# Four changes in a five-stage graph kernel: the experts' first product turned, list rows picked by TensorE, dense maxima placed between shares, rows normalised at the end of the convolutions

## What was changed

1. In the attention loops the indirect DMA of list rows is gone. The edge terms are read back as 68 rows of 96 edges by three plain transfers, and a one-hot matrix (made once for both loops, kept in DRAM) picks them in one float32 product into PSUM, where VectorE reads 96 in place of 128 edges.

```diff
-                        e.wait_ge(*high_out[b % 2].at(16 * (b // 2 + 1)))
-                        if b >= 2:
-                            e.wait_ge(*listed_out.at(b - 1))
-                        e.indirect_dma_start(lls[b % 2][:, :, :].rearrange("p e c -> p (e c)"), None,
-                                             k.LISTS[b % 2],
-                                             indirect(k.lists[:, b:b + 1])).then_inc(*ll_in[b % 2].by(16))
...
+                if loops:
+                    for g, ts in enumerate(GROUPS):
+                        e.wait_ge(*hot_rows_made.at(g + 1))
+                        e.dma_start(k.PICK[:, ts[0] * P:(ts[-1] + 1) * P],
+                                    hot_rows[:, 0:len(ts) * P]).then_inc(*picks_out.by(16))
                 for b in range(T):
                     x = b % 2
                     e.wait_ge(*sl_made.at(b + 1))
+                    e.dma_start(k.LIN[x][0:ROWS * LINE].rearrange("(p c) -> p c", p=128),
+                                sls[x][:, :, :].rearrange("p w c -> p (w c)")).then_inc(*lin_out[x].by(16))
                     if b >= 2:
-                        e.wait_ge(*ll_in[x].at(16 * (b // 2)))
-                    lin = k.LIN[x].rearrange("p c -> (p c)")
-                    e.dma_start(k.LIN[x], sls[x][:, :, :].rearrange("p w c -> p (w c)")).then_inc(*lin_out[x].by(16))
+                        e.wait_ge(*picked.at(b - 1))
+                    if loops:
+                        e.wait_ge(*picks_out.at(16 * (b // 4 + 1)))
+                    e.dma_start(picks[x][:, :], k.PICK[:, b * P:b * P + P]).then_inc(*rows_in[x].by(16))
                     e.wait_ge(*lin_out[x].at(16 * (b // 2 + 1)))
-                    e.dma_start(k.LISTS[x][:, 0:320],
-                                lin.rearrange("(r c) -> r c", c=320)).then_inc(*low_out[x].by(16))
-                    e.dma_start(k.LISTS[x][0:2 * W - 1, 320:640],
-                                lin[320:2 * W * 320].rearrange("(r c) -> r c", c=320)).then_inc(*high_out[x].by(16))
+                    for n in range(3):
+                        e.dma_start(rows[x][:, n * LINE:n * LINE + LINE],
+                                    k.LIN[x][n * LINE:n * LINE + ROWS * LINE].rearrange(
+                                        "(r c) -> r c", c=LINE)).then_inc(*rows_in[x].by(16))
+                    e.wait_ge(*rows_in[x].at(64 * (b // 2 + 1)))
+                    e.sem_inc(rows_token.sem, 1)
                     if b + 4 < T:
...
-                    ll, ds = lls[b % 2], dms[b % 2]
+                    ll, ds = k.PS[0:P, 4, 0:LIST].rearrange("p (e c) -> p e c", c=5), dms[b % 2]
                     d, s4 = SD[:, b, 4:8], SD[:, b, 0:4]
-                    e.wait_ge(*ll_in[b % 2].at(16 * (b // 2 + 1)))
+                    e.wait_ge(*picked.at(b + 1))
...
-                                    off[:, :].unsqueeze(1).broadcast_to([P, 4, 128]),
...
+                def row_numbers(g):
+                    n = len(GROUPS[g]) * P
+                    e.wait_ge(*numbers_spread.at(g + 1))
+                    if g > 0:
+                        e.wait_ge(*picks_out.at(16 * g))
+                    e.tensor_scalar(hot_rows[:, 0:n], k.PS[0:ROWS, 5 + 2 * (g % 2), 0:n], part[0:ROWS, 0:1], None,
+                                    ALU.is_equal).then_inc(*hot_rows_made.by())
...
+                        m = e.matmul(k.PS[0:ROWS, 5 + 2 * (g % 2), x * P:x * P + P],
+                                     k.lists[:, t:t + 1].broadcast_to([P, ROWS]), k.ident[0:P, 0:P], start=True,
+                                     stop=True)
...
+                def pick(u, times):
+                    e.wait_ge(rows_token.sem, 1).then_inc(rows_token.sem, -1)
+                    e.wait_ge(terms_token.sem, 1).then_inc(terms_token.sem, -1)
+                    e.matmul(k.PS[0:P, 4, 0:LIST], picks[u % 2][:, :], rows[u % 2][:, :], start=True,
+                             stop=True).then_inc(*picked.by(1, times))
...
+                    if turning:
+                        pick(u + 1, times)
                     add_up(u, times)
```

```diff
+    SLOTS = [0, 7, 0, 7]
...
+    def sync(self, e):
+        for x in range(2):
+            self.load(e, x, self.early)
...
+                def load_masks(bs):
+                    for b in bs:
                         if b >= 3:
                             e.wait_ge(*neg_used.at(b - 2))
                         two_starts(e, negs[b % 3][:, :], k.NEG[b], neg_in[b % 3])
...
-                    for b in range(T):
-                        e.wait_ge(*neg_in[b % 3].at(32 * (b // 3 + 1)))
-                        if b >= 2:
-                            e.wait_ge(*neg_used.at(b - 1))
-                        e.tensor_tensor_reduce(out=junk[b % 2][:, :], in0=SR[:, :], in1=negs[b % 3][:, :], scale=1.0,
-                                               scalar=-HUGE, op0=ALU.subtract, op1=ALU.max,
-                                               accum_out=M[:, b:b + 1]).then_inc(*neg_used.by())
...
+                load_masks(range(0, 16))
+                e.wait_ge(*masked.at(T))
+                counts.load(e, 2, ads_in[0])
+                load_masks(range(16, 22))
+                e.wait_ge(*masked.at(2 * T))
+                counts.load(e, 3, ads_in[1])
+                load_masks(range(22, T))
...
+                        m = e.matmul(k.PS[0:P, n % 8, x * P:x * P + P], (sc, c1)[v][:, t:t + 1].broadcast_to([P, P]),
+                                     k.ident[0:P, 0:P], start=True, stop=True)
+                    m.then_inc(*rows_full.by())
...
                         lo, n = span(x)
-                        w = work[(u - 3) % 9]
+                        w = work[(u - 3) % 7]
                         e.wait_ge(*added.at(u - 2))
                         e.activation(w[:, 0:n], w[:, 0:n], ACT.Exp, bias=s2[:, j:j + 1]).then_inc(*exped.by())
...
+                def maximum(b):
+                    e.wait_ge(*neg_in[b % 3].at(32 * (b // 3 + 1)))
+                    e.tensor_tensor_reduce(out=negs[b % 3][:, :], in0=SR, in1=negs[b % 3][:, :], scale=1.0,
+                                           scalar=-HUGE, op0=ALU.subtract, op1=ALU.max,
+                                           accum_out=M[:, b:b + 1]).then_inc(*neg_used.by())
...
+                e.wait_ge(*rows_read.at(7))
+                for b in SETS[0]:
+                    maximum(b)
+                maxima_terms(0)
...
+                        w = work[u % 7]
+                        if j == 0:
+                            e.wait_ge(*half_read.at(2 * x + 2))
                         e.wait_ge(*relued.at(u + 1))
-                        e.tensor_tensor(w[:, 0:n], w[:, 0:n], R2[:, lo:lo + n], ALU.add).then_inc(*added.by())
+                        e.tensor_tensor(w[:, 0:n], w[:, 0:n], R2[x % 2][:, 0:n], ALU.add).then_inc(*added.by())
+                        if x > 0 and j == 5:
+                            finish(x - 1)
...
-                        e.scalar_tensor_tensor(v, v, CAP, counts(x, j), ALU.min, ALU.mult).then_inc(*masked.by())
-                        if j == T - 1:
-                            e.wait_ge(*multiplied.at(T * (x + 1)))
...
+                        if x < 3 and j in (1, 4, 7, 10, 13, 16):
+                            maximum(SETS[x + 1][j // 3])
+                        if x < 3 and j == 17:
+                            maxima_terms(x + 1)
+                finish(3)
```

```diff
+                if not more:
+                    e.wait_ge(*self.finished.now())
+                    self.end.vector_tile(e, t)
...
                      bias=self.k.epsc[0:P, :]).then_inc(*self.root.by())
+    def vector_tile(self, e, t):
+        e.bn_stats(self.st[:, t, :], self.src[:, t, :]).then_inc(*self.stats.by())
+        e.wait_ge(*self.stats.at(3 * t + 1))
+        e.bn_aggr(self.mv[:, t, :], self.st[:, t, :]).then_inc(*self.stats.by())
+        e.wait_ge(*self.root.at(t + 1))
+        e.reciprocal(self.rs[:, t, 1:2], self.rs[:, t, 0:1]).then_inc(*self.stats.by())
+        e.wait_ge(*self.stats.at(3 * t + 3))
+        e.tensor_scalar(self.dst[:, t, :], self.src[:, t, :], self.mv[:, t, 0:1], self.rs[:, t, 1:2],
+                        ALU.subtract, ALU.mult).then_inc(*self.normed.by())
...
+            first = None if made else LayerNorm(k, c, k.X, XN)
+            turned = Transposed(k, XN, XT, first.normed if first else None)
```

```diff
+    def sync(self, e, b2):
         e.dma_start(self.consts[:, :, :], self.CC.rearrange("(e p) w -> p e w", p=128)).then_inc(*self.con_in.by(16))
-        e.dma_start(self.b2s[:, :], b2).then_inc(*self.b2_in.by(16))
+        e.dma_start(self.b2s[:, :, :].rearrange("p e n -> p (e n)"),
+                    broadcast_row(b2.rearrange("e n -> (e n)"), 128)).then_inc(*self.b2_in.by(16))
         for x in range(8):
             e.dma_start(self.w1[:, x, :, :],
                         self.W1[x].rearrange("(k p) n -> p k n", p=128)).then_inc(*self.w1_in.by(16))
-        self.scalar_w2(e, range(4 if self.hid == 1024 else 8))
...
```

(151 more changed lines are left out.)

416 lines of the change are left out of this document (202 added, 214 removed).

## The program it belongs to

```python
edge_index = stack([src, dst])
x = x + L0_gnn(layernorm(x))   # 4-head attention over the edges and self loops, elu, + input
x = x + L0_ffn(layernorm(x))   # mixture, 8 experts, 2 chosen, hidden 256, residual
x = x + L1_gnn(layernorm(x))   # 4-head attention, relu, then 1-head attention of width 256
x = x + L1_ffn(layernorm(x))   # a gated recurrence over the rows
x = x + L2_gnn(layernorm(x))   # 3 graph convolutions
x = x + L2_ffn(layernorm(x))   # mixture, hidden 1024, expert input normalised again
x = x + L3_gnn(layernorm(x))   # 1 graph convolution
x = x + L3_ffn(layernorm(x))   # mixture, hidden 512
...
def attention(h, src, dst):
    e = leaky_relu(a_s[src] + a_d[dst], 0.2)
    p = exp(e - segment_max(e, dst)[dst])
    return segment_sum(p * h[src], dst) / (segment_sum(p, dst) + 1e-16)
def expert(t, W1, b1, W2, b2):
    return gelu(t @ W1 + b1) @ W2 + b2
```

## Where the time went without the edit

| stretch (us) | stage | PE | DVE | ACT | POOL | PE clock |
|---|---|---|---|---|---|---|
| 480 to 560 | first attention loop | 58.42 | 70.06 | 35.36 | 60.80 | 0.77 |
| 880 to 960 | mixture, hidden 256 | 74.97 | 43.81 | 19.88 | 60.18 | 0.98 |
| 1440 to 1520 | second attention loop | 57.15 | 62.76 | 34.39 | 62.63 | 0.79 |
| 1920 to 2000 | dense attention, its maxima | 0.76 | 62.14 | 6.66 | 0.00 | 0.50 |
| 2080 to 2160 | dense attention, its shares | 67.73 | 53.41 | 43.36 | 0.00 | 0.94 |
| 2480 to 2560 | recurrence | 72.33 | 61.17 | 53.05 | 0.00 | 1.00 |
| 4000 to 4080 | mixture, hidden 1024 | 80.00 | 25.50 | 21.72 | 19.75 | 1.00 |
| 4720 to 4800 | mixture, hidden 512 | 80.00 | 32.24 | 21.67 | 38.13 | 1.00 |

### One profiled run, no edit

The page is one execution under the profiler, slowest core; times in us unless marked ns, Lnnn a source line. Parts: engine busy times, 40 slices in busy tenths (PEclk is TensorE's granted clock), DMA queues, the critical chain, the costliest instruction groups (busy, mean ns, idle before and its releaser), DMA issues. The chain is left out here.

```text
span 4936.4 us, 65636 instructions
## 1 busy us (share of the span) xinstructions
PE 3680.8 (75%) x22326; PEld 3067.1 (62%) x22326; DVE 2855.7 (58%) x7818; ACT 1611.2 (33%) x4225; POOL 1367.7 (28%) x1316
## 2 busy tenths in 40 slices
PE   3666674863666660797999999799994899957696
PEld 2455553752555550576688888689994566757564
DVE  6788885554777746666477777742215333351544
ACT  1334341211434330563466666521100222220121
POOL 6777751717777710000000000000000222100242
PEclk8777775976777775898999999999996999979797
DMA  5454542334454528210000000044443111144113
GB/s 150 130 143 137 149 118 77 95 97 114 135 151 135 149 77 228 64 39 14 1 1 1 1 1 1 19 121 114 121 116 130 64 34 34 46 123 131 62 65 107
DMA packets 196898, 431.02 MB, mean 87 GB/s; under 512 B 59162, under 2 KB 124766, under 8 KB 196197
## 3 DMA queue, kind: packets, MB, share of 16 engines
q1 hardware_dynamic: 98026, 207.26, 15.2%
q0 software_dynamic: 72128, 180.10, 13.1%
q10 hardware_dynamic: 26418, 39.62, 2.6%
HBM read 343.24 MB, written 87.82 MB: 87 GB/s over the span
## 5 line engine op out<-in xcount | busy, mean ns | idle before, releaser
L787 POOL DMA_INDIRECT sb<-features,sb x850 | 899.4, 1058 | 262.1 <-issue 255.7
L1807 PE MATMUL ps<-sb 128*128 128x125 f32 x5400 | 690.1, 284 | 73.8 <-DVE sb L1866 73.0
L1807 PEld LDWEIGHTS ps<-sb 128*128 128x128 f32 x5400 | 638.0, 192 | 125.9 <-DVE sb L1866 115.1
L2092 PE MATMUL ps<-sb 125*125 125x256 f16 x5000 | 570.0, 275 | 15.8 <-DVE sb L2190 15.8
L2092 PEld LDWEIGHTS ps<-sb 125*125 125x125 f16 x5000 | 557.5, 138 | 21.0 <-issue 16.0
L135 POOL IOTA sb<- 128x56 f32 (+9 forms) x30 | 5.4, 215 | 1684.5 <-POOLq L1549 1623.5
L1833 ACT ACTIVATE sb<-ps 128x125 f32<-128x125 f32 x1350 | 359.8, 276 | 257.1 <-PE ps L1807 256.9
L2824 ACT ACTIVATE sb<-ps,sb 128x128 f32<-128x128 f32 x784 | 220.4, 376 | 605.3 <-PE ps L2749 603.7
L1051 PE MATMUL ps<-sb 128*125 128x260 f32 x1700 | 387.8, 387 | 38.0 <-PEq L1049 37.5
L1051 PEld LDWEIGHTS ps<-sb 128*125 128x125 f32 x1700 | 317.4, 189 | 107.7 <-issue 56.4
L2739 PE MATMUL ps<-sb 128*128 x896 | 373.8, 550 | 5.7 <-DVE sb L2797 1.7
(11 more groups left out here) (317 smaller groups left out, 5653.6 us busy)
## 6 DMA issues: line engine op xcount, KB each, us to landing
sb<-adj SPq DMA_DIRECT2D x112, 683.6 KB
neg<-sb SPq DMA_DIRECT2D x25, 683.6 KB
adj<-sb SPq DMA_DIRECT2D x25, 683.6 KB
sb<-neg SPq DMA_DIRECT2D x25, 683.6 KB
sb<-rows_y SPq DMA_DIRECT2D x30, 560.0 KB
sb<-in_L_ffn_W ACTq DMA_DIRECT2D x16, 1024.0 KB, 14.3
sb<-features,sb POOLq DMA_INDIRECT x850, 2.9
sb<-adj ACTq DMA_DIRECT2D x13, 683.6 KB
```

The costliest lines, as they stand in the source:

```text
L787: e.indirect_dma_start(hgs[i % 4][:, w, :], None, k.HR, indirect(ids[i % 3][:, w:w + 1])).then_inc(*hg_in[i % 4].by(16))
L1807: return e.matmul(k.PS[:, b, 0:NC], V[:, y, row, :], self.old_h(n)[:, y, :], start=False, stop=y == 1, skip_group_check=True)
L2092: m = e.matmul(self.k.PS[0:P, v % 2, 0:D], self.ads[v % self.RING][:, j * P:j * P + P], part[:, j, :], start=j == 0 and x == 0, stop=j == ...
```

## Measured

The edit saved 8.3% of the run time.

The changed kernel took 4524.55 us (median of 4 runs, 4522.22 to 4526.74) where the kernel before took 4931.93 us beside it: a ratio of 0.9174, 95% interval 0.9158 to 0.919. That is 407 us less.

A forecast was written before the change was run, and what follows sets the result against it. The prediction took the kernel as a chain of stages, each term counting where its stage is bound; -75 -135 -38 -74 -36 = -358 us gave 4572 us, predicted as 4575 us, range 4490 to 4670.

The forecast's parts named there:

- five stretches: Whole kernel: attention loops -75 us, dense attention -135, mixture slots -38, ahead of the slots -74, mixture ends -36.
- Dense attention: Dense stage: -123 us from first issue to first product, -12 us from smaller bubbles between shares; together -135 us.
- Attention loops: Both attention loops, 50 blocks: without the list gather each block falls by about 2 us; -75 us in all.
- The first half: Attention loops: GpSimd issues without a pause; each list gather takes 1.66 us and 0.30 us of issue.
- The deduction: Attention loops: making the one-hot rows and waits for the longer path through DRAM reduce the gain to 75 us.
- Slots of the mixtures: Mixture slots: -31 us for hidden 1024, -7 for hidden 512, 0 for hidden 256; together -38 us.
- the price of a record of the turned product: Mixture slots, hidden 1024: 32 records at the recurrence's 0.127 us make the first product 4.1 us for 3.6.
- The feared other side: Mixtures: 0.19 us weight load beside 0.105 streaming per record loses about 464 us, ending at 5070; chance of slower 0.03.
- Ahead of the slots: Mixture starts: early normalisation and ScalarE freed from weight loads give -74 us over three mixtures.
- The split: Ahead of the slots: 33 us off the second mixture, as much off the third, 8 us off the first.
- Ends of the mixtures: After the last slot: the bias product goes three times, fetching then bounds the tails; -12 us each, -36 us.

## Afterwards

### Why the prediction was right, and where its terms were off

The prediction said 4575 us, with 4490 to 4670 as its range; measured were 4524.55 us. Its direction holds, and each of the five stretches that it named became shorter. Its sum was 358 us where 407 were gained, and it comes this near in part because errors go both ways: three terms were too small, by 27, 26 and 28 us, and two too large, by 12 and 17.

**The main cause.** The kernel is a chain of stages, and the change takes work and waits out of five places of it. The largest is the dense attention, 123 of the 411 us of span: its maxima no longer stand ahead of the first product but beside TensorE, and the counts arrive during the stage before. With all 25 maxima ahead of the first product again the kernel took 46.7 us more (4571.21), and with the counts loaded in the dense stage again 28.6 us more (4553.16). Of the other four, the loops hang on the gathers of GpSimd, the slots on the transposes, and the way to the first slot on ScalarE's starts of weights and on the normalisation; runs show each of these, below. The ends of the mixtures were read from the timelines alone.

**Dense attention, 135 us forecast, 123 measured.** The forecast had the first product 40 us after the stage's first issue; it came after 50.6 us, where it had come after 163.4. The first maximum started after 13.2 us in place of 48.8, the maxima took 23.4 in place of 91.0, and from the last of them to the first product passed 14.0 in place of 23.5. In this last stretch the share's terms are now spread by TensorE, where they went through DRAM. With the counts loaded late the first maximum started after 28.6 us. That the rest of its gain is the way of the rows through DRAM is not shown, as it was not tried alone. The bubbles between the shares shrank by 10 us, where 12 were forecast. VectorE is at 69.68 of 80 us there beside TensorE's 73.54, so little more fits in.

**Attention loops, 75 us forecast, 102 measured.** The step was that GpSimd gathers without a pause, so that each of 50 blocks loses the 1.66 us of the list gather and its 0.30 us of issue, 98 us, less 23 for the one-hot rows and the longer path. The first half holds: with an 18th gather of rows that nothing reads added to each block the kernel took 59.5 us more, 1.19 us a block, and GpSimd still waited for nothing. The deduction is the part that missed. From the first to the last row gather the two loops lost 82 us. The list gathers had 48 us there in the first loop and 36 in the second, where one takes 1.24 us and not 1.66. The row gathers became longer in the first loop, from 1.040 to 1.073 us each, and shorter in the second, from 1.075 to 1.048, which nearly cancels; why they changed stays open. Another 20 us came from the ends of the loops, which the forecast left out: the last list gather had started only 18.22 and 16.16 us after the row gather before it. This was read from the timelines and not tried alone.

**Slots of the mixtures, 38 us forecast, 64 measured.** The step that failed was the price of a record of the turned product: 0.127 us, taken from the recurrence's 72.33 us for 568 records. That figure holds the ends of its groups: 24 records there take 3.06 us, though 19 of them in a row start every 0.112 us. In the mixture 32 records in a row start every 0.112 us too and take 3.57 us, where 4.1 were forecast. The old product took 3.44 us in the same measure, and the transposes 0.87 and not their busy time of 1.04. So in a slot with hidden 1024 the 0.87 us of transposes go and the product grows by 0.14, 7.98 to 7.25 us; with hidden 512 it went from 4.10 to 3.73. With the old product put back alone the kernel took 4583.46 us, 58.9 more. The 7 us for hidden 512 do not follow from the forecast's own prices either: half of 0.55 us in each of 56 slots is 15, and 22 came. That hidden 256 gains nothing, since GpSimd's two transfers a slot bind it, was right (1.3 us).

A weight load's record lasts 192 ns, and both loads and product records start every 112 ns, so the loads run beside the products. By the Trainium skill, "TensorE: Matmul & The Clock Gate", "Step-by-step: what each phase is for", TensorE pulls a weight load ahead of running products; the trace agrees. The feared other side, a load of 0.19 us on top of each record's streaming, did not happen. Its 0.105 us of streaming stands in no row; the old product shows 0.107 us for 128 columns.

**Ahead of the slots, 74 us forecast, 57.5 measured.** The step was that ScalarE is held by the weight starts and that the normalisation moves under the convolution. Both are so, and the queue is the larger half: with the weights back on ScalarE's queue the kernel took 59.8 us more (4584.39), with the normalisation back at the mixture's start 27.7 us more (4552.22). The two add to more than 57.5. With the weights on ScalarE and the normalisation early, 101.6 and 100.7 us pass to the first slot gather of the second and third mixture; the old kernel had 111.5 and 93.7, nearly the same together. So the early normalisation is worth little while the starts hold ScalarE. The likely reason is that the two overlapped in the old kernel, where VectorE waited 20.93 us for its root; both put back together was not tried. The split was off: 33, 33 and 8 us were forecast for the second, third and first mixture, and 34.4, 21.4 and 1.7 came. In the first mixture nothing was held: VectorE waited 0.61 us for its root before the change.

**Ends of the mixtures, 36 us forecast, 63.5 measured.** The step was 12 us for each, for the product of the biases that goes, with fetching as the bound. So far it holds: the additions begin 11.0, 11.8 and 9.6 us earlier. It left out two things of the change. The two additions to a tile no longer follow each other, so that ten of them take 4.05 us in place of 5.17, 17 us in the three mixtures, and they wait 4 us less for the fetched parts. And the output is stored by parts: the last mixture ends 4.5 us after its last addition, where 14.5 us passed. These parts were read from the timelines and not tried alone.

### What to carry to other kernels

Look for the engine whose issue never pauses, here GpSimd at 1.35 us a gather, and take whole instructions off it; a cheap product of TensorE and plain transfers are a good trade for one indirect DMA. Start large weights from a queue whose engine computes nothing in that stage: the same transfers cost 60 us on ScalarE. Work moved beside another engine must find both a free engine and its data there, so move the loads one stage forward together with it. Take the price of a record from start to start in a long run of equal records, and not from the busy time of short groups.

### What the runs showed of the hardware that was not expected

A float32 product with 128 moving columns and a weight load for each record starts a record every 0.112 us. That is only 4% dearer by the column than with 512: from start to start 32 such records took 3.57 us, and 8 records of 512 columns 3.44.

VectorE's new copy of W1 stretches GpSimd's scatter. With hidden 512 the scatter beside it takes 1.48 us, a median of 1.477 us in place of 0.987; with hidden 1024, where the copy lies elsewhere in the slot, it stays at 0.990 us. With the old first product put back, and so without the copy, it is 0.987 us with hidden 512 again. The timeline of the changed kernel:

```profile
4403.56 0.69 DVE L2874 COPY sb<-sb 128x1024 f32 x1
4403.64 1.48 POOL L2817 DMA_INDIRECT rows_y<-sb  x1 [1.37 <-DVE sb L2893]
```

By the Trainium skill, "SBUF — State Buffer", "SBUF: two separate sides", a float32 copy within SBUF on VectorE locks GpSimd out of a shared port while it writes descriptors; the 0.5 us longer scatter beside a 0.69 us copy agrees. TensorE binds the slot there (80.00 of 80 us), so it costs nothing yet.

Starting weights holds the engine that starts them: 12 starts of weights kept ScalarE for 29 us (3493.67 to 3522.55) when they were put back on its queue. 26 starts of counts kept it for 25.32 us when the counts were loaded in the dense stage, and for 16.79 us before the change.
